# A transformer block on eight cores: GpSimd's rests one step later, its diagonals for the scan, and three stage borders rewritten

## The chip, the cores and the metric

The kernel runs on the 8 cores of one Trainium2 chip. Each core takes 4 of the 32 batch entries and does the whole block on them; nothing is exchanged between cores. The time is that of the slowest core, in microseconds (us), as the device measures it. Before the change the median of three runs is 302.38 us (301.52 to 302.41).

## The reference

`x` is 32 x 64 x 256, the context 32 x 128 x 256. Three sublayers are added to `x` in turn; all is fp32:

```
x = x + xattn(layernorm(x), ctx)   # 16 query heads over 4 key heads of 128, rms-norm and rotation of q and k, softmax over 128 context keys + 64 own, wo
x = x + scan(layernorm(x))         # x_dbl = x W -> low rank dt, B, C (16 states); dt = softplus(...); A = -exp(A_log)
                                   # h = exp(dt A) h + dt B x;  y = C h + D x
x = x + ffn(layernorm(x))          # itself: h = rmsnorm(x); x' = x + causal attention, 16 heads of 128
                                   # then rmsnorm, top 6 of 16 experts (176 wide) by softmax + a shared expert (352 wide)
```

## The kernel before, in words

A core has 256 tokens, as two tiles of 128 tokens (two batch entries each). Matrix products run in three passes of a shorter fp32 form: each operand is split into a high part (ScalarE rounds it, `Weights.round`, line 110) and a rest (operand minus high part, `Weights.rest`, line 115), and TensorE adds high x high, high x rest and rest x high. Weights come in 53 pieces through a ring of 12 slots; VectorE makes the rests of about half of the pieces, GpSimd those in `POOL_RESTS`.

Every engine has its program written out in order, with semaphores between them. A stage is a `Block`; all engines meet at its end.

- Cross-attention (`xa_`, 0 to 117.4 us of the trace): 8 steps, `XA_ORDER`, each one group of four heads on one tile. In `run(s)` TensorE projects for step s + 2 (`project_q`, `project_context`, `project_kv`), turns the softmax's probabilities (`p_turn`, line 837), multiplies them with the values, turns q and k of step s + 1, makes its scores (line 828), and applies `wo`. GpSimd in `run(s)`: it scales the probabilities of the first batch entry (`normalise(s, 0)`, line 719, tile `xa_PR`), issues one table DMA in the first three steps, rotates and scales q and k of step s + 2 (`norms`, lines 704, 699, 712, 699) and makes the rest of the piece in `XA_SPLITS[s][1]`. ScalarE scales the probabilities of the second batch entry. VectorE has its own rests between its rotations and the copy `PT1` (line 619), which the turn of k waits for. `ScanInputs` (`si_`) prepares tile 0 of the scan in the last two steps.
- Scan (`ss_`, 117.7 to 157.1 us): 16 rounds q, each four states on one half of the channels of one tile (8 rounds each). For a round ScalarE makes decays exp(dt A) (4 instructions, line 994); TensorE makes the inputs `BX` as one product of the turned `u` with a 128 x 512 matrix of four diagonals of B (line 1080, `make_input`); VectorE scans (line 1037) and multiplies by C (`read_out`, `ss_cy`, line 1024); GpSimd adds pairs of states (`ss_cs`, line 1063); TensorE adds up (line 1096). The diagonals are made by ScalarE, four instructions for each pair of rounds (line 981). Tile 1's inputs are prepared in between, in the rounds 0 to 6.
- Self-attention (`sa_`, 157.3 to 233.1 us), 16 heads, and mixture of experts (`me_`, 233.4 us to the end), 25 units of 128 rows. Unit i starts with gate and up products (`gates(i)`), from the third on after unit i - 2's gate and product have been read; routing runs beside the first two.

The lines of `run(s)` on GpSimd and of the waits that matter in the scan are:

```
for j in XA_SPLITS[s][1]:          # GpSimd, at the end of run(s)
    w.rest(pool, j)
pe.wait_ge(b_diagonal, q // KD + 1)   # make_input(q), ahead of the product into BX
pe.wait_ge(state_full, q - BB_RING + 1)
```

Of the kernel before, what the change touches and what calls it, by code (L numbers as in the profile page):

```python
# [150 lines left out]
class ScanInputs:  # L151
# [8 lines left out]
    def __init__(self, nc, ctx, X, t, tables):  # L160
# [138 lines left out]
def cross_attention(nc, X, xd, d, w, tables, first):  # L299
# [6 lines left out]
    with ExitStack() as ctx:  # L306
# [95 lines left out]
        def _(act):  # L402
# [67 lines left out]
            def run(s):  # L470
# [457 lines left out]
def selective_scan(nc, X, w, tables, first):  # L928
# [12 lines left out]
    ON_POOL = Q - 2  # L941
    with ExitStack() as ctx:
# [7 lines left out]
        UT, on_diagonal = [sb(f"UT{t}", [P, KD, P]) for t in range(NT)], [sb(f"on_diagonal{t}", [P, DSTATE, P]) for t in range(NT)]  # L950
# [25 lines left out]
        def _(act):  # L976
            def diagonals(q):
                t, _, states = batch(q)
                act.wait_ge(inputs[t].bc_first, 1)
                for n in states:  # L980
                    last = act.activation(on_diagonal[t][:, n, :], ident[:], ACT.Copy, scale=inputs[t].BT[:, n:n + 1])
                last.then_inc(b_diagonal, 1)

            diagonals(0)
            first.keep_u(act, M[0], UT[0])
            act.wait_ge(consts, 1)
            for q in range(Q):
# [19 lines left out]
                if q == 6:  # L1007
# [745 lines left out]
```

## Time and profile before

| | |
|---|---|
| median of three runs | 302.38 us |
| profiled execution, its own time | 301.73 us |
| its span on the slowest core (core 2) | 299.7 us |
| busy: TensorE, VectorE, ScalarE, GpSimd | 261.1, 182.2, 187.8, 145.0 us |
| cross-attention steps 2, 3, 4 on core 2 | about 11.5 us each |
| scan stage, first to last instruction | 117.7 to 157.1 us |

TensorE is busy for 87% of the span. Busy matmuls are modelled, and the share is a mean over stages with different limits, so each stage is read by its own waits: a row of the timeline says how long an engine stood idle before an instruction, and which instruction released it.

### The profile page before, as it was taken

Reading aid. Unit: us, or ns where it says so; the run is one execution under the profiler, and the core shown is the slowest. Engines: PE = TensorE matmul, PEld = TensorE weight load, DVE = VectorE, ACT = ScalarE, POOL = GpSimd, SP = SyncE. Lnnn points to the kernel's source line nnn. Section 1 sums busy time; section 2 is a strip of 40 time slices with the busy share of each in tenths; the row PEclk is TensorE's granted clock in tenths of the full one; section 3 lists DMA queues with packets and bytes.
Section 4 is the critical chain, followed back from the end, with each engine's and each line's share of the span. In section 5 each row is a group of like instructions: output and inputs, shape, how many; then the busy total and the mean of one; then the engine's idle time right before and its main releaser. Section 6 shows DMA issues by size and latency. Waiting matters only on the chain. (4 is left out here: it accounts for less than half of the span.)

```text
span 299.7 us, 5536 instructions; the slowest of 8 cores (296.7 to 299.7 us)
## 1 busy us (share of the span) xinstructions
PE 261.1 (87%) x1902; PEld 234.3 (78%) x1902; DVE 182.2 (61%) x417; ACT 187.8 (63%) x595; POOL 145.0 (48%) x152
## 2 busy tenths in 40 slices
PE   5587988889879696888967999999998799999994
PEld 4476967879769585454547899999997689999993
DVE  3677876666697526688984444434443446776762
ACT  3467997787778475798912466555544476566631
POOL 3387595585674441134410376776556034344342
PEclk9869999999999799999999999999999999999999
DMA  5997962620272021100000203432334415563001
GB/s 143 318 328 259 153 173 72 191 76 0 70 209 73 0 71 37 36 2 0 0 0 3 70 2 79 120 81 93 105 107 137 129 54 163 167 190 116 2 1 35
DMA packets 9883, 28.96 MB, mean 97 GB/s; under 512 B 1184, under 2 KB 2592, under 8 KB 9632
## 3 DMA queue, kind: packets, MB, share of 16 engines
q1 hardware_dynamic: 9024, 26.16, 28.5%
q0 software_dynamic: 688, 2.39, 4.0%
q8 instruction: 15, 0.25, 0.3%
q14 instruction: 12, 0.10, 0.1%
q10 hardware_dynamic: 144, 0.07, 0.1%
HBM read 29.13 MB, written 0.26 MB: 98 GB/s over the span
## 5 line engine op out<-in xcount | busy, mean ns | idle before, releaser
L115 POOL TENSOR_TENSOR w_low<-w_raw,w_high 128x1024 fp32r<-128x1024 f32 (+1 forms) x23 | 51.4, 2234 | 14.7 <-ACT w_high L110 13.6
L110 ACT ACTIVATE w_high<-w_raw 128x1024 fp32r<-128x1024 f32 (+1 forms) x53 | 50.1, 947 | 5.4 <-DMA w_raw<-w_attn_dram 5.4
L1581 POOL TENSOR_TENSOR me_HH<-me_hw,me_HH 128x256 fp32r<-128x256 f32 x25 | 22.2, 888 | 38.1 <-ACT me_HH L1487 38.0
L115 DVE TENSOR_TENSOR w_low<-w_raw,w_high 128x768 fp32r<-128x768 f32 (+1 forms) x30 | 34.1, 1138 | 4.3 <-ACT w_high L110 4.2
L126 PE MATMUL sa_J<-sa_HT,w_high 128*128 128x256 f32 x128 | 24.7, 291 | 0.9 <-DVE sa_HT L1285 0.9
L1319 POOL TENSOR_TENSOR sa_PR<-sa_PR,sa_rinv 128x256 f32<-128x256 f32 x16 | 9.8, 613 | 30.2 <-DVE sa_rinv L1262 30.2
L1037 DVE TENSOR_TENSOR_SCAN ss_state<-ss_decay,ss_BX 128x512 f32<-128x512 f32 x16 | 19.4, 1215 | 5.0 <-ACT ss_decay L994 4.5
L126 PE MATMUL me_ACC<-w_high,me_HH 128*128 128x256 f32 x100 | 22.2, 285 | 0.2
L1487 ACT ACTIVATE me_HH<-me_hw 128x256 fp32r<-128x256 f32 x25 | 10.5, 418 | 18.1 <-DVE me_hw L1552 17.7
L126 PE MATMUL xa_J<-w_high,xa_XT 128*128 128x256 f32 (+1 forms) x60 | 19.6, 379 | 1.5 <-DVE xa_XT L544 0.9
L1063 POOL TENSOR_TENSOR ss_cs<-ss_cy 128x256 f32<-128x256 f32 x14 | 10.2, 725 | 21.9 <-DVE ss_cy L1024 21.8
L126 PEld LDWEIGHTS sa_J<-sa_HT,w_high 128*128 128x128 f32 x128 | 19.5, 189 | 1.1 <-DVE sa_HT L1285 1.1
L1209 ACT ACTIVATE sa_PR<-sa_S,sa_nmax 128x128 f32<-128x128 f32 x32 | 11.5, 363 | 14.1 <-DVE sa_nmax L1257 14.1
L994 ACT ACTIVATE ss_decay<-si_dt,A 128x126 f32<-128x126 f32 x64 | 19.3, 385 | 0.0
L126 PE MATMUL me_G<-me_HT,w_high 128*128 128x256 f32 x100 | 18.8, 281 | 0.4 <-ACT me_sg L1481 0.4
L126 PE MATMUL me_U<-me_HT,w_high 128*128 128x256 f32 x100 | 18.7, 279 | 0.0
L837 PE MATMUL xa_T<-ident,xa_PR 128*128 128x128 f32 x64 | 9.7, 279 | 9.7 <-POOL xa_PR L719 9.7
L1552 DVE TENSOR_TENSOR me_hw<-me_C,me_hu 128x256 f32<-128x256 f32 x22 | 9.3, 425 | 14.4 <-PE me_C L1610 14.3
L126 PE MATMUL sa_J<-sa_HT,w_low 128*128 128x256 f32 x64 | 17.9, 280 | 0.0
L126 PEld LDWEIGHTS me_ACC<-w_high,me_HH 128*128 128x128 f32 x100 | 16.9, 188 | 1.0 <-POOL me_HH L1581 0.5
L704 POOL TENSOR_TENSOR xa_t<-xa_t 128x512 f32<-128x512 f32 x8 | 16.2, 2019 | 3.1 <-DVE xa_t L555 3.0
L699 POOL TENSOR_TENSOR xa_qn<-xa_t,xa_rs 128x512 f32<-128x512 f32 (+1 forms) x16 | 15.2, 948 | 4.9 <-ACT xa_rs L429 3.3
(256 smaller groups left out, 852.4 us busy)
## 6 DMA issues: line engine op xcount, KB each, us to landing
w_raw<-w_attn_dram SPq DMA_DIRECT2D x28, 512.0 KB, 6.0
w_raw<-w_moe_dram SPq DMA_DIRECT2D x25, 384.0 KB, 3.8
sel_e<-sel_e_dram POOLq DMA_DIRECT2D x1, 1408.0 KB, 7.8
sel_bc<-sel_bc_dram POOLq DMA_DIRECT2D x1, 768.0 KB, 10.3
xa_ctx_raw<-ctxT_dram SPq DMA_DIRECT2D x2, 256.0 KB, 9.1
plain<-plain_dram SPq DMA_DIRECT2D x1, 324.0 KB, 17.1
X<-x_dram SPq DMA_DIRECT2D x2, 128.0 KB, 6.4
xa_tab<-rope_norm_dram SPq DMA_DIRECT2D x1, 256.0 KB, 7.8
```

The lines of the kernel that those rows point to most:

```text
L110: act.activation(self.part(HI, j), self.raw(j), ACT.Copy).then_inc(self.rounded, 1)
L115: engine.tensor_tensor(self.part(LO, j), self.raw(j), self.part(HI, j), ALU.subtract).then_inc(self.ready(j)[0], 1)
L126: last = pe.matmul(out, lhs(a), rhs(b), start=start and (a, b) == THREE[0], stop=stop and (a, b) == THREE[-1], **kw)
L699: return pool.tensor_tensor(qn[s % 2][:, heads, :], t1[s % 2][:, heads, :], rs[s % 2][:, heads, None].broadcast_to([P, heads.stop - heads. ...
L704: pool.tensor_tensor(t1[s % 2][:, 0:4, :], t1[s % 2][:, 0:4, :], t2[s % 2][:, 0:4, :], ALU.add).then_inc(t_sum, 1)
L994: last = act.activation(decay[q % DECAY_RING][:, m, :, 1:], inputs[t].dt[:, half, :].rearrange("p (b l) -> p b l", l=LEN)[:, :, 1:], ACT.E ...
L1037: dve.tensor_tensor_scan(state[q % RING][:].rearrange("p m t -> p (m t)"), decay[q % DECAY_RING][:].rearrange("p m b l -> p (m b l)"), BX[ ...
L1063: pool.tensor_tensor(cs[q % RING][:], cy[q % RING][:, 0:2, :], cy[q % RING][:, 2:4, :], ALU.add).then_inc(cs_full, 1)
L1209: last = act.activation(PR[h % 2][:, t, :], S[h % 2][:, t * P:(t + 1) * P], ACT.Exp, bias=nmax[h % 2][:, t:t + 1], accum_out=rsum[h % 2][: ...
L1319: pool.tensor_tensor(PR[h % 2][:], PR[h % 2][:], rinv[h % 2][:, :, None].broadcast_to([P, NT, P]), ALU.mult).then_inc(pr_full, 1)
L1487: act.activation(HH[i % 2][:, HI], hw[i % 2][:], ACT.Copy).then_inc(hh_hi, 1)
L1581: pool.tensor_tensor(HH[i % 2][:, LO], hw[i % 2][:], HH[i % 2][:, HI], ALU.subtract).then_inc(hh_full, 1)
```

## The change

1. GpSimd's rest of the piece in `XA_SPLITS[s][1]` moves from the end of `run(s)` to `run(s + 1)`, behind `normalise(s + 1, 0)` (and the DMA).
2. GpSimd makes all diagonals of B, as one instruction of 128 x 512 for a pair of rounds; the first in the cross-attention stage, the second at the start of the scan, the others behind the state sums 0, 2, 5, 7, 9 and 11. ScalarE makes none. GpSimd also negates A, and ScalarE's exp of A moves from the end of the stage to step 6. Turning `u` of tile 0 moves ahead of the stage's end.
3. In the scan ScalarE makes the decays of rounds 0, 1, 2 in front of tile 1's first copy, and of 3, 4, 5 further ahead of the next ones; VectorE normalises tile 1 behind its first scan; TensorE's turn and expansion for tile 1 move one round back.
4. The sum X2, its squares and the root for the last norm are made in the self-attention stage, tile by tile; the first gate products run their two passes with the high part of the activations ahead of the router's product (line 1631 before), the third behind it.

GpSimd in the cross-attention, from the second half of `norms(3)` (in step 1) to `norms(4)` (in step 2): `xa_qn` is the scaled q or k, `xa_PR` the probabilities. Before:

```order
L699 TENSOR_TENSOR xa_qn<-xa_t,xa_rs 128x384
L115 TENSOR_TENSOR w_low<-w_raw,w_high 128x1024
L719 TENSOR_TENSOR xa_PR<-xa_PR,xa_rinv 128x384
L730 DMA sel_e<-sel_e_dram 128x2816
L704 TENSOR_TENSOR xa_t<-xa_t 128x512
L699 TENSOR_TENSOR xa_qn<-xa_t,xa_rs 128x512
```

And after, the same place:

```order
L707 TENSOR_TENSOR xa_qn<-xa_t,xa_rs 128x384
L727 TENSOR_TENSOR xa_PR<-xa_PR,xa_rinv 128x384
L738 DMA sel_e<-sel_e_dram 128x2816
L115 TENSOR_TENSOR w_low<-w_raw,w_high 128x1024
L712 TENSOR_TENSOR xa_t<-xa_t 128x512
L707 TENSOR_TENSOR xa_qn<-xa_t,xa_rs 128x512
```

The rest has moved from in front of the probabilities and the DMA to behind them, ahead of the next rotation.

GpSimd in the second half of the scan, after: `ss_cs` are the state sums, `si_dt` and `si_u` tile 1's step sizes. Before, these rows are four sums, the two `si_` rows and ten sums.

```order
L1077 TENSOR_TENSOR ss_cs<-ss_cy 128x256
L283 TENSOR_TENSOR si_dt<-si_rz,si_lz 128x256
L285 TENSOR_TENSOR si_u<-si_dt,si_XF 128x256
L1077 TENSOR_TENSOR ss_cs<-ss_cy 128x256 x2
L276 TENSOR_TENSOR ss_on_diagonal<-ident,si_BT 128x512
L1077 TENSOR_TENSOR ss_cs<-ss_cy 128x256 x2
L276 TENSOR_TENSOR ss_on_diagonal<-ident,si_BT 128x512
```

The diagonals of rounds 8 and 9 stand behind the sum of round 5, those of rounds 10 and 11 behind the sum of round 7, and so on to rounds 14 and 15 behind sum 11.

ScalarE at the scan's start, after; before, a group of four diagonals stood ahead of each second group of decays (line 981), and `si_XF` ahead of round 1's decays:

```order
L1006 ACTIVATE ss_decay<-si_dt,A 128x2x63 x12
L206 ACTIVATE si_XF<-ss_M 128x256
L1006 ACTIVATE ss_decay<-si_dt,A 128x2x63 x4
L223 ACTIVATE si_BT<-ss_M 128x16
L224 ACTIVATE si_DL<-ss_M 128x128
L225 ACTIVATE si_BC<-ss_M 32x128
L1006 ACTIVATE ss_decay<-si_dt,A 128x2x63 x8
```

The core of the diff:

```diff
     def diagonals(self, pool, out, states, full):
+        pool.tensor_tensor(out, self.tables["ident"][:][:, None, :].broadcast_to([P, len(states), P]),
+                           self.BT[:, states[0]:states[0] + len(states), None].broadcast_to([P, len(states), P]), ALU.mult).then_inc(full, 1)
@@ GpSimd, cross-attention
                 if s == TILE0_LAST + 1:
                     first.deviation(pool)
+                if s:
+                    for j in XA_SPLITS[s - 1][1]:
+                        w.rest(pool, j)
                 if s + 2 < XA_STEPS:
                     norms(s + 2)
-                for j in XA_SPLITS[s][1]:
-                    w.rest(pool, j)
+            pool.wait_ge(first.bc_first, 1)
+            pool.wait_ge(tables["a_exp"], 1)
+            pool.tensor_scalar(tables["A"][:], tables["A"][:], -1.0, None, ALU.mult).then_inc(tables["a_exp"], 1)
+            first.diagonals(pool, tables["first_diagonal"][:], list(range(WIDE)), tables["b_diagonal"])
@@ TensorE and ScalarE, end of cross-attention
+            pe.wait_ge(first.rz_full, 1)
+            first.turn_u(pe, scan_banks[0])
+            first.keep_u(act, scan_banks[0])
@@ scan
+    DIAGONALS_BEHIND = {0: 4, 2: 6, 5: 8, 7: 10, 9: 12, 11: 14}
...
+                if q in DIAGONALS_BEHIND:
+                    diagonals(DIAGONALS_BEHIND[q])
-                if q % KD == 0 and q + KD < Q and (q + KD) % PER_TILE:
-                    diagonals(q + KD)
-                if q == 0:
+                if q == 2:
                     second.keep(act, M[0])
-                if q == 2:
+                if q == 3:
                     second.low_rank(act, M[1])
-                if q == 4:
+                if q == 5:
                     second.magnitude(act, M[0])
@@ self-attention, end
+            for t in range(NT):
+                act.wait_ge(x2_full, t + 1)
+                last = act.activation(sqs[:, t, :], X2[:, t, :], ACT.Square, scale=DIM ** -0.5, accum_out=msq[:, t:t + 1])
...
+            for t, done in enumerate(((acc_first, 1), (wo_done, HEADS))):
+                dve.wait_ge(*done)
...
@@ experts, TensorE
-            keep_warm(pe, C[1], ident, 6)
+            keep_warm(pe, C[1], ident, 1)
...
+            first_gates(((HI, HI), (LO, HI)), ht_hi)
             pe.wait_ge(xf_full, KD)
...
-            gates(0)
+            first_gates(((HI, LO),), ht_full)
             gates(1)
```

## Rows read from the trace of the kernel before

**Rows 1.** Timeline, TensorE, step 3: start us, us, instruction, idle before and releaser.

```profile
64.81 0.66 PE L837 MATMUL xa_T<-ident,xa_PR 128*128 128x128 f32 x4 [1.26 <-POOL xa_PR L719]
...
68.48 0.38 PE L815 MATMUL xa_T<-ident,xa_qn 128*128 128x128 f32 x2
```

**Rows 2.** Timeline, GpSimd, steps 2 and 3.

```profile
61.57 2.40 POOL L115 TENSOR_TENSOR w_low<-w_raw,w_high 128x1024 fp32r<-128x1024 f32 x1
63.93 0.82 POOL L719 TENSOR_TENSOR xa_PR<-xa_PR,xa_rinv 128x384 f32<-128x384 f32 x1
65.02 2.29 POOL L704 TENSOR_TENSOR xa_t<-xa_t 128x512 f32<-128x512 f32 x1 [0.27 <-DVE xa_t L555]
67.78 1.04 POOL L699 TENSOR_TENSOR xa_qn<-xa_t,xa_rs 128x512 f32<-128x512 f32 x1 [0.47 <-ACT xa_rs L429]
71.73 0.46 POOL L712 TENSOR_TENSOR xa_t<-xa_t 128x128 f32<-128x128 f32 x1 [2.91 <-DVE xa_t L555]
```

**Rows 3.** Timeline, VectorE, step 3.

```profile
62.17 0.17 DVE L586 RECIPROCAL xa_rinv<-xa_rsum 128x2 f32<-128x2 f32 x1 [0.51 <-ACT xa_PR L457]
...
64.95 1.22 DVE L115 TENSOR_TENSOR w_low<-w_raw,w_high 128x1024 fp32r<-128x1024 f32 x1
67.38 0.69 DVE L619 COPY xa_PT<-xa_T 128x512 f32<-128x512 f32 x1 [1.20 <-PE xa_T L837]
```

**Rows 4.** Timeline, VectorE, step 1, and step 4's end.

```profile
38.37 0.17 DVE L586 RECIPROCAL xa_rinv<-xa_rsum 128x2 f32<-128x2 f32 x1 [0.52 <-ACT xa_PR L457]
...
41.16 3.46 DVE L115 TENSOR_TENSOR w_low<-w_raw,w_high 128x1024 fp32r<-128x1024 f32 x2
...
84.65 2.68 DVE L601 TENSOR_SCALAR diag<-ident,plain 128x128 f32<-128x128 f32 x2
```

**Rows 5.** Timeline, GpSimd, steps 1 and 4.

```profile
40.89 0.60 POOL L730 DMA_DIRECT2D smask_r<-smask_dram  x1
...
84.65 2.40 POOL L115 TENSOR_TENSOR w_low<-w_raw,w_high 128x1024 fp32r<-128x1024 f32 x1
```

**Rows 6.** Timeline, TensorE, steps 1, 5 and 6.

```profile
45.36 0.41 PE L815 MATMUL xa_T<-ident,xa_qn 128*128 128x128 f32 x2 [0.53 <-DVE xa_PT L619]
...
88.36 0.66 PE L837 MATMUL xa_T<-ident,xa_PR 128*128 128x128 f32 x4 [1.72 <-POOL xa_PR L719]
...
99.86 1.10 PE L837 MATMUL xa_T<-ident,xa_PR 128*128 128x128 f32 x8 [2.60 <-POOL xa_PR L719]
```

**Rows 7.** Timeline, VectorE, step 6; then one window (PEclk third from the end).

```profile
100.06 1.24 DVE L115 TENSOR_TENSOR w_low<-w_raw,w_high 128x1024 fp32r<-128x1024 f32 x1 [0.81 <-ACT w_high L110]
...
101.82 0.40 DVE L196 TENSOR_SCALAR si_xn<-X,si_mv,si_rstd 128x256 f32<-128x256 f32 x1
...
102.00:103.00 1.00, 1.00 (x3) 0.76 (x3) 0.22 (x1) 0.58 (x1) 0.00 (x0) 0.50 0.00 0
```

**Rows 8.** Timeline, scan: ScalarE's diagonals, TensorE's input product, VectorE's scans, GpSimd's sum.

```profile
117.78 1.28 ACT L981 ACTIVATE ss_on_diagonal<-ident,si_BT 128x128 f32<-128x128 f32 x4 [2.37 <-PEq L306]
...
137.22 1.12 PE L1080 MATMUL ss_BX<-ss_on_diagonal,ss_UT 128*128 128x512 f32 x2 [0.47 <-ACT ss_UT L272]
...
120.61 1.22 DVE L1037 TENSOR_TENSOR_SCAN ss_state<-ss_decay,ss_BX 128x512 f32<-128x512 f32 x1 [0.51 <-PE ss_BX L1080]
...
140.07 1.21 DVE L1037 TENSOR_TENSOR_SCAN ss_state<-ss_decay,ss_BX 128x512 f32<-128x512 f32 x1
...
152.25 1.21 DVE L1037 TENSOR_TENSOR_SCAN ss_state<-ss_decay,ss_BX 128x512 f32<-128x512 f32 x1
...
141.95 0.73 POOL L1063 TENSOR_TENSOR ss_cs<-ss_cy 128x256 f32<-128x256 f32 x1 [0.98 <-DVE ss_cy L1024]
```

**Rows 9.** Timeline, border to the experts: VectorE, then TensorE.

```profile
234.97 0.62 DVE L1504 TENSOR_SCALAR me_xn<-X,me_rr 128x256 f32<-128x256 f32 x2 [1.84 <-ACT me_rr L1467]
...
237.45 1.06 PE L1631 MATMUL me_C<-plain,me_XF 128*128 128x16 f32 x8 [0.47 <-DVE me_XF L1507]
...
241.85 0.47 PE L126 MATMUL me_G<-me_HT,w_high 128*128 128x256 f32 x2 [0.41 <-ACT me_sg L1481]
```

More of the change, by code:

```diff
@@ L949, in selective_scan @@
         state, cy = ([sb(f"{n}{j}", [P, WIDE, P]) for j in range(RING)] for n in ("state", "cy"))
-        UT, on_diagonal = [sb(f"UT{t}", [P, KD, P]) for t in range(NT)], [sb(f"on_diagonal{t}", [P, DSTATE, P]) for t in range(NT)]
+        on_diagonal = {j: sb(f"on_diagonal{j}", [P, WIDE, P]) for j in range(1, Q // KD)}
+        on_diagonal[0] = tables["first_diagonal"]
         cs = [sb(f"cs{j}", [P, 2, P]) for j in range(RING)]
@@ L976, in _ @@
         def _(act):
[L977 to L986, printed above, removed]
+            act.wait_ge(tables["a_exp"], 2)
             for q in range(Q):
@@ L1006, in _ @@
                     second.logarithm(act)
-                if q == 6:
-                    diagonals(PER_TILE)
-                    second.keep_u(act, M[1], UT[1])
+                if q == 7:
+                    second.keep_u(act, M[1])
         @block.vector
@@ L1040, in _ @@
                     read_out(q - 1)
+                else:
+                    second.normalise(dve)
                 if q == 3:
@@ L1053, in _, with diagonals @@
         def _(pool):
+            def diagonals(q):
+                t, _, states = batch(q)
+                pool.wait_ge(inputs[t].bc_first, 1)
+                inputs[t].diagonals(pool, on_diagonal[q // KD][:], states, b_diagonal)
             second.constants(pool)
+            diagonals(KD)
             second.deviation(pool)
@@ L1074, in make_input @@
             def make_input(q):
-                t, half, states = batch(q)
+                t, half, _ = batch(q)
                 pe.wait_ge(b_diagonal, q // KD + 1)
@@ L1101, in _ @@
             pe.wait_ge(tables["diag_full"], 1)
-            first.turn_u(pe, M[0])
-            for q in range(2):
-                spread_c(q)
             pe.wait_ge(first.xf_full, 2)
@@ L1107, in _ @@
                 make_input(q)
-            second.turn(pe, M[0])
+            for q in range(2):
+                spread_c(q)
             skip(0)
@@ L1118, in _ @@
                     add_up(q - 2)
+                if q == 0:
+                    second.turn(pe, M[0])
                 if q == 1:
                     second.project(pe, M[1])
-                if q == 2:
+                if q == 3:
                     second.expand(pe, M[0])
@@ L1398, in _ @@
             output(HEADS - 1)
+            keep_warm(pe, S[1], ident, 5)
 def mixture_of_experts(nc, X, X2, d, out, w, tables):
@@ L1603, in gates, with first_gates @@
                     mm.then_inc(full, 1)
+            def first_gates(passes, parts):
+                pe.wait_ge(parts, KD)
+                for which, (bank, full) in enumerate(((G, G_full), (U, U_full))):
+                    for a, b in passes:
+                        for c in range(KD):
+                            at = (which * KD + c) * P
+                            mm = pe.matmul(bank[0][:, 0:TOKENS], w.part(a, ME_FIRST)[:, at:at + P], HT[:, b, c, :],
+                                           start=(a, b, c) == (HI, HI, 0), stop=(a, b, c) == (HI, LO, KD - 1), skip_group_check=True)
+                    if (HI, LO) in passes:
+                        mm.then_inc(full, 1)
             def spread(i):
@@ L1627, in _ @@
             keep_warm(pe, C[1], ident, 4)
+            pe.wait_ge(*w.ready(ME_FIRST))
+            first_gates(((HI, HI), (LO, HI)), ht_hi)
             pe.wait_ge(xf_full, KD)
```

61 lines of the change are left out of this document (32 added, 29 removed).

## The prediction

> **What bounds the kernel now.** I read the chain that ended last first: it reaches back only to the squares at 233.4 us, because all engines meet at the end of each stage. So a stage is worth what its own last wait is worth, and the timeline of each engine is the view for it.
>
> Cross-attention: TensorE is busy, but in each of the steps 1 to 7 it waits for GpSimd's scaled probabilities. In step 3 the wait is 1.26 us, ending at 64.81 [rows 1]. GpSimd starts them at 63.93 because it makes a weight rest of 2.40 us from 61.57 on [rows 2]; the reciprocal that they need was ready at 62.34 [rows 3]. Later in the step GpSimd stands idle for 2.91 us [rows 2]: there is room for the rest.
>
> A second fact decides what the move is worth. VectorE's two small products with the identity begin at 84.65, with a GpSimd rest of 2.40 us, and take 2.68 us [rows 4, 5]; they end 0.28 us behind it. GpSimd's addition at 65.02 takes 2.29 us [rows 2], beside a VectorE rest that ends at 66.17 [rows 3]: 1.15 us of waiting, 1.14 of work. In step 1 two VectorE rests take 3.46 us where one takes 1.22 [rows 3, 4]. So where both read two tiles in the scratch memory, one waits for the whole of the other's instruction. VectorE's work on the accumulators shows no such thing.
> The Trainium skill says the same (SBUF — State Buffer, "SBUF: two separate sides"): the port pair shared by VectorE and GpSimd is an exclusive lock, and whoever starts first keeps it for the instruction. By that rule the rest, in its new place, blocks VectorE; the trace agrees at the places above.
>
> Scan: from scan 8 (140.07) to scan 15 (152.25) rounds follow at 1.74 us, 3.48 a pair [rows 8]; ScalarE with decays and diagonals fills the pair, VectorE nearly does. From the first instruction (117.78) to scan 15 it is 34.5 us.
>
> **Cross-attention, by steps.** Step 3 after: probabilities 62.4 to 63.2, so TensorE's turn no longer waits; it comes 1.4 us earlier, at about 63.4, when its projection is done. GpSimd's rest then holds 63.2 to 65.6. VectorE's own rest, ready at 64.95 [rows 3], is held to 65.6 and ends at 66.8; the copy behind it (0.69) ends at 67.45. The turn of k needs that copy and could have come at 68.48 - 1.41 = 67.07 [rows 1], so TensorE waits 0.4 us there. Everything behind (values, scores, maxima, exps, reciprocal) follows the turn of k: the step gains 68.48 - 67.45 = 1.0 us. Step 4 likewise, 1.0.
> Step 2: the table DMA (0.60 us of GpSimd's queue [rows 5]) now stands ahead of the rest too, so VectorE's rest is held 0.6 us longer: gain 0.4.
> Step 1: the reciprocal is ready at 38.54; probabilities to 39.4, DMA to 40.0, rest to 42.4. VectorE's first rest (ready at 41.16) runs 42.4 to 43.6; GpSimd's addition, waiting since 42.4, takes the turn as it did before (1.15), and the second rest runs to 45.9, the copy to 46.55. The turn of k was at 45.36 [rows 6]: this step loses 1.2 us.
> Step 5: the wait was 1.72 [rows 6], 0.46 more than usual, because of the identity products held by the rest. That goes too: 1.5.
> Step 6: TensorE waited 2.60 us [rows 6]. The probabilities come 1.5 us earlier, but the turn of q behind them waits for ScalarE's rounding and copy, and VectorE's rest starts at 100.06 [rows 7], just ahead of GpSimd's (after its root, about 100.2). GpSimd's rest then runs 101.3 to 103.65, and tile 0's normalisation on VectorE (101.82 before [rows 7]) waits until then; TensorE's turn of it waits for that. I take 0.5 for step 6. Step 7 gains 0.4 more, less 0.2 for the exp of A ahead of ScalarE's exps. At the stage's end turning and copying u is added behind the step sizes: about 0.3 later than the border would be. Steps 6 and 7 with the border: 0.4.
> Sum: -1.2 + 0.4 + 1.0 + 1.0 + 1.5 + 0.4 = 3.1 us gained. Bounds: without the holds each of steps 1 to 5 would gain 1.26 to 1.72, 7 us in all; with twice the holds about 1.
>
> **Scan.** ScalarE loses 32 instructions in 8 groups (1.28 us the first [rows 8]), and u is turned already: the first scan, 2.83 us behind the first instruction, comes at about 1.4 (four decays about as long as four diagonals, the input product 1.12 plus 0.2 at the start). A gain of 1.4. ScalarE then makes decays 0 to 2 in one go, and the stalls ahead of scans 1 and 3 shrink. Tile 1's chain is the next thing late: project, low rank, expand (now one round later on TensorE), magnitude, exp, log stand ahead of decay 6. Walking through the orders I get scan 6 at 14.4 us behind the stage's first instruction; scan 8 could follow at 17.9, where it was 22.3 [rows 8].
> Now the diagonals. GpSimd's product of 128 x 512 is not in the trace. Nearest: the scaling of 128 x 512 with one broadcast operand, 1.04 us, and the same size with two full operands, 1.14 [rows 2]; above, 1.20, half of the rest's 2.40 for 1024 [rows 2]; below, 0.73, the price of a sum of 256 [rows 8]. I take 1.04.
> The diagonals of rounds 8, 9 stand behind sum 5. A sum starts 1.88 us after the next scan has started (140.07 to 141.95 [rows 8]) and takes 0.73. So from scan 6: 1.88 + 0.70 (sum) + 1.04 (diagonals) + 0.05 + 1.12 (input product) + 0.05 = 4.8 us until scan 8 can start, where 3.48 is wanted. The same loop closes for scans 10, 12 and 14: sum 7, 9, 11, diagonals, product. Each pair takes 4.8. Before, the product for scan 10 was long there, since ScalarE made its diagonals rounds ahead. So scan 14 comes at 14.4 + 4 x 4.8 = 33.6, scan 15 at 35.4, against 34.5 before: the scan stage is 0.9 us slower, although 4.4 us were in hand at scan 8. Bounds: diagonals at 0.73: -0.3; at 1.20: +1.5; diagonals never last: scan 6 + 9 x 1.74 = 30.1, a gain of 4.4.
>
> **Border to the experts.** The squares begin while the second tile is added, and the root is done before the engines meet: the normalisation, which waited 1.84 us for it [rows 9], comes 0.4 earlier. The first gates' eight products (the router's eight records take 1.06 with their fill [rows 9]; I take 0.95) stand ahead of the router's, which began at 237.45 released by VectorE [rows 9]: with 0.4 gained it could start at 237.05 and starts at 237.6. Routing on VectorE hangs on it and releases the third unit's gates at 241.85 [rows 9]; TensorE's own work before them only turns a wait of 0.41 into one of 1.5. Net +0.1 (from -0.4, the product order costing nothing, to +0.5).
>
> **Sum.** 301.73 is the profiled execution's own time (span 299.7 and 2.0 around it): 301.73 - 3.1 + 0.9 + 0.1 = 299.6. The median before, 302.38, lies 0.65 above that execution, which would make 300.3 of it; I say 299.8. About 0.3% (0.9 us) is what a measurement can tell from no change: faster means below 301.5, slower above 303.3.
>
> **Rivals.**
> - The forecast: waits for probabilities go, VectorE's rests are held, the diagonals set the pace from scan 6 on. 298 to 301.4. Chance 0.5.
> - The diagonals are not last: if they cost so little, or TensorE has so much in hand, that scans 8 to 15 keep 1.74, the time is 299.8 - 0.9 - 4.4 = 294.5; with part of it 297. For it: GpSimd idles 1 us before each sum [rows 8]. Against: the order puts them behind a sum that itself needs the scan before. 0.17.
> - The hold is short or falls elsewhere: steps 1 to 5 gain 7 us rather than 2.7, 295.5. For it: the holds are read from four places only. Against: they fit to 0.1 us each. 0.1.
> - Slower: TensorE's clock. Before, after waits of 2.60 us and little work, the window at 102 us shows a granted clock of 0.50, the lower of the two levels (1.2 GHz) [rows 6, 7]. In the scan TensorE would now wait 1.3 us in each of four pairs. At the lower level the input product takes 2.2 us instead of 1.12, and the loop 5.9: 4 x 1.1 = 4.4 us more, 304.2. It decides once the waits in the scan come as long as in step 6. Against: of the waits before only the longest has it behind it, and 1.3 us is half of that. 0.12.
> - Little of it happens: the steps give what the scan takes, 301.7. 0.11.
>
> **Chances.** Faster: 0.5 x 0.93 + 0.17 + 0.1 = 0.735. Within 0.3%: 0.035 + 0.11 = 0.145. Slower: 0.12. The range for 8 in 10 reaches into the second and third case and to the doubtful edge of no change: 295 to 302.3.
>
> **What would show it.** In the changed trace: no wait for `xa_PR` in steps 1 to 5, but GpSimd's rest directly behind it, VectorE's rest of 1.8 us beside it, and the turn of k waiting for `xa_PT`; step 1 longer than before. In the scan: the wait ahead of scans 8, 10, 12, 14 is for the input product, which waits for GpSimd's diagonals; pairs of 4.8 us. Router product not before 237.4 minus the shift. Wrong if pairs are 3.5 us, if VectorE's rest keeps 1.2 us beside GpSimd's, or if the clock falls in the scan.

## The result and the profile after

The changed kernel takes 305.56 us (median of 5 runs, 304.08 to 306.01) against 302.38: ratio 1.009, 95% interval 1.007 to 1.012. It is slower by 0.9%, which is clear of the 0.3% that a measurement can tell from no change; the prediction said 299.8 us, 295.0 to 302.3. The profiled execution took 305.58 us, its slowest core (7) has a span of 303.8 us, and the mean granted clocks of the cores are 0.966 to 0.987 (0.983 to 0.994 before).

Four landmarks cut the span: the first turn of probabilities, scan 0, scan 15, the end. Medians over the eight cores, us; the last two kernels are experiments told below.

| stretch | before | after | diagonals earlier | both edits, 32 bytes |
|---|---|---|---|---|
| start to first turn of probabilities | 29.1 | 29.9 | 29.3 | 29.1 |
| to scan 0 (cross-attention) | 91.05 | 89.97 | 89.1 | 85.0 |
| scan 0 to scan 15 | 31.65 | 33.84 | 27.48 | 27.49 |
| scan 15 to the end | 147.2 | 148.4 | 149.05 | 146.95 |

TensorE in steps 1 to 4, after, core 7 (start us, us, instruction, idle before and its releaser):

```profile
48.10 0.66 PE L829 MATMUL xa_T<-ident,xa_qn 128*128 128x128 f32 x2 [3.26 <-DVE xa_PT L627]
57.50 0.60 PE L851 MATMUL xa_T<-ident,xa_PR 128*128 128x128 f32 x4
62.37 0.41 PE L829 MATMUL xa_T<-ident,xa_qn 128*128 128x128 f32 x2 [1.09 <-DVE xa_PT L627]
68.86 0.60 PE L851 MATMUL xa_T<-ident,xa_PR 128*128 128x128 f32 x4
72.90 0.41 PE L829 MATMUL xa_T<-ident,xa_qn 128*128 128x128 f32 x2 [0.27 <-DVE xa_PT L627]
```

The waits for GpSimd's `xa_PR` ([rows 1]: 1.26) are gone, and the wait moved to the turn of k, for VectorE's copy, as forecast. But step 1's is 3.26 us. GpSimd beside it, steps 1 and 3:

```profile
40.03 0.60 POOL L738 DMA_DIRECT2D smask_r<-smask_dram  x1
40.65 2.41 POOL L115 TENSOR_TENSOR w_low<-w_raw,w_high 128x1024 fp32r<-128x1024 f32 x1
43.01 1.28 POOL L712 TENSOR_TENSOR xa_t<-xa_t 128x512 f32<-128x512 f32 x1
44.88 1.40 POOL L707 TENSOR_TENSOR xa_qn<-xa_t,xa_rs 128x512 f32<-128x512 f32 x1 [0.59 <-ACT xa_rs L434]
...
68.67 2.40 POOL L115 TENSOR_TENSOR w_low<-w_raw,w_high 128x1024 fp32r<-128x1024 f32 x1
71.03 2.25 POOL L712 TENSOR_TENSOR xa_t<-xa_t 128x512 f32<-128x512 f32 x1
```

and VectorE:

```profile
41.81 5.55 DVE L115 TENSOR_TENSOR w_low<-w_raw,w_high 128x1024 fp32r<-128x1024 f32 x2
47.28 0.68 DVE L627 COPY xa_PT<-xa_T 128x512 f32<-128x512 f32 x1
58.97 2.65 DVE L115 TENSOR_TENSOR w_low<-w_raw,w_high 128x1024 fp32r<-128x1024 f32 x1
...
70.43 1.72 DVE L115 TENSOR_TENSOR w_low<-w_raw,w_high 128x1024 fp32r<-128x1024 f32 x1
```

In step 3 all is as forecast: VectorE's rest, ready at 70.43, gets the port when GpSimd's rest ends and is done at 72.15; GpSimd's addition waits (2.25 us for 1.28 of work). In step 1 the addition takes 1.28 at once, although VectorE's rest has been waiting since 41.81: GpSimd went first twice in a row. So the first of VectorE's two rests starts only at about 44.2, and the two take 5.55 us where [rows 4] had 3.46.

TensorE's clock behind the 3.26 us wait (windows; PEclk is third from the end):

```profile
46.00:47.00 1.00, 0.00 (x0) 0.00 (x0) 1.00 (x1) 0.07 (x1) 0.27 (x1) 1.00 0.00 0
48.00:50.00 2.00, 1.90 (x6) 1.71 (x7) 0.85 (x2) 0.00 (x0) 0.00 (x0) 0.50 0.00 0
50.00:54.00 4.00, 4.00 (x17) 3.86 (x15) 2.18 (x7) 2.41 (x6) 0.82 (x2) 0.50 0.11 26
136.00:139.00 3.00, 2.67 (x8) 1.49 (x9) 0.67 (x2) 3.00 (x12) 0.94 (x2) 0.51 0.00 0
160.00:163.00 3.00, 3.00 (x14) 3.00 (x15) 2.30 (x9) 0.89 (x4) 0.04 (x2) 0.50 0.03 5
```

0.50 is the lower level (1.2 GHz). It follows the wait in step 1, the wait ahead of scan 8 (on all eight cores; on core 5 it costs nothing, since it comes with the scan itself), and on this core the border to self-attention. The cores tell its price: in step 1 cores 2 and 3 kept 1.00 and took 14.3 us from one turn of the probabilities to the next, five others 15.8 to 16.0, core 7 17.25 (12.25 before). The fall in step 6 ([rows 7]), which all eight cores had before, is left on five of them.

The scan: GpSimd, TensorE's input products and VectorE's scans around scans 8 and 10.

```profile
134.50 0.72 POOL L1077 TENSOR_TENSOR ss_cs<-ss_cy 128x256 f32<-128x256 f32 x1 [0.88 <-DVE ss_cy L1031]
135.19 1.04 POOL L276 TENSOR_TENSOR ss_on_diagonal<-ident,si_BT 128x512 f32<-128x512 f32 x1
...
140.35 0.72 POOL L1077 TENSOR_TENSOR ss_cs<-ss_cy 128x256 f32<-128x256 f32 x1 [3.41 <-DVE ss_cy L1031]
141.03 1.03 POOL L276 TENSOR_TENSOR ss_on_diagonal<-ident,si_BT 128x512 f32<-128x512 f32 x1
...
136.33 2.05 PE L1096 MATMUL ss_BX<-ss_on_diagonal,si_UT 128*128 128x512 f32 x2 [2.44 <-issue]
142.12 1.13 PE L1096 MATMUL ss_BX<-ss_on_diagonal,si_UT 128*128 128x512 f32 x2 [0.85 <-POOL ss_on_diagonal L276]
...
138.47 1.22 DVE L1043 TENSOR_TENSOR_SCAN ss_state<-ss_decay,ss_BX 128x512 f32<-128x512 f32 x1 [2.33 <-ACT ss_decay L1006]
143.34 1.22 DVE L1043 TENSOR_TENSOR_SCAN ss_state<-ss_decay,ss_BX 128x512 f32<-128x512 f32 x1 [0.90 <-ACT ss_decay L1006]
148.22 1.22 DVE L1043 TENSOR_TENSOR_SCAN ss_state<-ss_decay,ss_BX 128x512 f32<-128x512 f32 x1 [1.36 <-issue]
```

The diagonals take 1.04 us, as taken, and scans 8, 10, 12 follow at 4.87 us, 4.8 forecast. The releaser "ScalarE decay" is nominal: that decay had long been done, the product at 142.12 ended last. At scan 8 the product takes 2.05 us, because the clock fell in the wait ahead of it; from scan 6 to scan 8 it is 5.83 us on this core.

Border to the experts (VectorE, then TensorE), against [rows 9]:

```profile
235.44 0.76 DVE L1337 TENSOR_TENSOR X<-sa_ACC,X 128x256 f32<-128x256 f32 x2 [0.49 <-PE sa_ACC L126]
237.68 0.70 DVE L1526 TENSOR_SCALAR me_xn<-X,me_rr 128x256 f32<-128x256 f32 x2 [1.48 <-PEq L1152]
...
240.81 0.96 PE L1665 MATMUL me_C<-plain,me_XF 128*128 128x16 f32 x8
245.10 0.47 PE L126 MATMUL me_G<-me_HT,w_high 128*128 128x256 f32 x2 [1.33 <-ACT me_sg L1503]
```

From the addition to the normalisation it is 2.24 us (2.60 before), from there to the router 3.13 (2.48 before).

And something that no step of the prediction had. The experts' second product and its weight loads, before and then after (core 0; count | busy, mean ns | idle):

```profile
L126 PE MATMUL me_ACC<-w_high,me_HH 128*128 128x256 f32 x100 | 22.2, 285 | 0.2
L126 PEld LDWEIGHTS me_ACC<-w_low,me_HH 128*128 128x128 f32 x50 | 9.4, 188 | 0.0
```

```profile
L126 PE MATMUL me_ACC<-w_high,me_HH 128*128 128x256 f32 x100 | 22.5, 288 | 0.2
L126 PEld LDWEIGHTS me_ACC<-w_low,me_HH 128*128 128x128 f32 x50 | 9.6, 192 | 0.0
```

The same products of the same shape take 1% longer and the weight loads 2% longer, on every core, at a granted clock of 1.00.

### The profile page after: what moved, and what is told of

Read it like the earlier page. It is cut to its first block and busy times, and to the rows that moved or that the text cites. A ratio compares the mean times of both kernels' runs of the same rounds, so it can differ in the third digit from the quotient of the medians.

```text
span 303.8 us, 5512 instructions; the slowest of 8 cores (299.6 to 303.8 us)
## 1 busy us (share of the span) xinstructions
PE 265.3 (87%) x1902; PEld 240.1 (79%) x1902; DVE 185.6 (61%) x416; ACT 178.6 (59%) x563; POOL 154.6 (51%) x160
## 5 line engine op out<-in xcount | busy, mean ns | idle before, releaser
L115 POOL TENSOR_TENSOR w_low<-w_raw,w_high 128x1024 fp32r<-128x1024 f32 (+1 forms) x23 | 52.4, 2279 | 7.2 <-ACT w_high L110 6.2
L115 DVE TENSOR_TENSOR w_low<-w_raw,w_high 128x768 fp32r<-128x768 f32 (+1 forms) x30 | 38.3, 1280 | 3.6 <-ACT w_high L110 3.5
L1509 ACT ACTIVATE me_HH<-me_hw 128x256 fp32r<-128x256 f32 x25 | 10.5, 418 | 19.1 <-DVE me_hw L1574 18.7
L126 PE MATMUL xa_J<-w_high,xa_XT 128*128 128x256 f32 (+1 forms) x60 | 20.3, 389 | 1.5 <-DVE xa_XT L552 0.9
L1096 PE MATMUL ss_BX<-ss_on_diagonal,si_UT 128*128 128x512 f32 x28 | 15.7, 646 | 6.2 <-POOL ss_on_diagonal L276 3.7
L1227 ACT ACTIVATE sa_PR<-sa_S,sa_nmax 128x128 f32<-128x128 f32 x32 | 11.5, 363 | 14.1 <-DVE sa_nmax L1283 14.1
L1283 DVE TENSOR_REDUCE sa_nmax<-sa_S 128x2 f32<-128x256 f32 x16 | 6.8, 425 | 17.5 <-PE sa_S L1378 17.5
L707 POOL TENSOR_TENSOR xa_qn<-xa_t,xa_rs 128x512 f32<-128x512 f32 (+1 forms) x16 | 15.9, 994 | 2.9 <-ACT xa_rs L434 0.9
```

The costliest lines, as they stand in the source:

```text
L115: engine.tensor_tensor(self.part(LO, j), self.raw(j), self.part(HI, j), ALU.subtract).then_inc(self.ready(j)[0], 1)
L126: last = pe.matmul(out, lhs(a), rhs(b), start=start and (a, b) == THREE[0], stop=stop and (a, b) == THREE[-1], **kw)
L707: return pool.tensor_tensor(qn[s % 2][:, heads, :], t1[s % 2][:, heads, :], rs[s % 2][:, heads, None].broadcast_to([P, heads.stop - heads. ...
L1096: pe.matmul(BX[q % BB_RING][:, :], inputs[t].UT[:, half, :], on_diagonal[q // KD][:], start=True, stop=True).then_inc(bx_full, 1)
L1227: last = act.activation(PR[h % 2][:, t, :], S[h % 2][:, t * P:(t + 1) * P], ACT.Exp, bias=nmax[h % 2][:, t:t + 1], accum_out=rsum[h % 2][: ...
L1509: act.activation(HH[i % 2][:, HI], hw[i % 2][:], ACT.Copy).then_inc(hh_hi, 1)
```

## The experiments

**Parts alone.** e1 puts GpSimd's rests back in their own step; e2 is the kernel before with the rests moved and nothing else.

```diff
-                if s:
-                    for j in XA_SPLITS[s - 1][1]:
-                        w.rest(pool, j)
                 if s + 2 < XA_STEPS:
                     norms(s + 2)
+                for j in XA_SPLITS[s][1]:
+                    w.rest(pool, j)
```

> The changed kernel with GpSimd's weight rests where they were, at the end of their own step behind the norms; all else as changed. Theory A (three separate losses: step 1's held port and the clock fall behind it, the scan's closed loop, and products 1 to 2% longer from the scan on): turns of the probabilities again 11.5 and 12.3 us apart in steps 0 and 1, and 11.55 in steps 2 to 4; scan 0 to scan 15 still 33.8 to 34.3 us against 31.65 before; time 0.5 to 1.5 us above the kernel before. Theory B (the loss lies in cross-attention alone and what follows is its consequence): scan 0 to 15 falls back towards 32 us and the time comes to the one of before or below it, 301 to 302.4. Theory C (the longer products, 288 ns against 285 in the experts, belong to the code behind the scan, not to cross-attention): they stay at 288.

Measured: 305.20 us, ratio 1.010 (1.007 to 1.013). Turns of the probabilities 11.5, 12.25 and 11.55 us apart again, scan 0 to 15 33.34 us on the seven cores whose clock did not fall ahead of scan 8; the products stay at 288. The two losses outside cross-attention are confirmed, but I expected 0.5 to 1.5 us and it is 2.9: from scan 15 on it is 149.0 us, 1.8 more than before, 1.4 of it in the experts and 0.5 in self-attention, at whose border the clock here fell on all eight cores.

> The kernel before with only GpSimd's weight rests moved behind the next step's first normalisation. Theory A: step 1 lasts 14.3 us on cores whose clock stays up and about 16 where it falls (12.25 before), step 2 11.4 to 12.4 (11.55), steps 3 to 5 10.5 each; so cross-attention as a whole gains 0.5 to 2 us and the time is 300.5 to 302. Rival: without the other edits the hold in step 1 stays below 1.5 us, cross-attention gains the 3 us that I forecast, and the time is 299.3. For the products in the experts: 285 ns as before if the border or the scan's new tiles made them longer, 288 if moved rests did.

Measured: 301.97 us, ratio 0.9995 (0.998 to 1.001); products 285. Step 1 takes 14.3, 15.9 or 17.2 us, steps 3 to 5 10.4 to 10.6. So the moved rests alone bring nothing, not 3.1 us; the first two steps with them lose what the others gain.

**The scan's loop.** e3 puts the diagonals of each pair behind an earlier sum, all but the first by one.

```diff
-    DIAGONALS_BEHIND = {0: 4, 2: 6, 5: 8, 7: 10, 9: 12, 11: 14}
+    DIAGONALS_BEHIND = {0: 4, 1: 6, 4: 8, 6: 10, 8: 12, 10: 14}
```

> The changed kernel with the diagonals of scans 6, 8, 10, 12 and 14 on GpSimd one sum earlier (behind sums 1, 4, 6, 8 and 10), all else as changed. Theory A (closed loop sum, diagonals, input product): the product no longer waits for diagonals from scan 10 on, pairs go back from 4.87 to 3.5 us, TensorE does not stand 2.7 us idle ahead of scan 8, so its clock stays up; scan 0 to 15 falls from 33.9 to 29.5 to 31 us, the time by 3 to 4.4 us to 301.2 to 302.6. Rival (GpSimd's port or the length of the product itself sets the pairs): pairs stay over 4.2 us and the time gains less than 1.5 us.

Measured: 298.90 us, ratio 0.989 (0.984 to 0.993), 6.7 us under the changed kernel. VectorE's scans 8 to 11 there (core 3):

```profile
135.29 1.21 DVE L1043 TENSOR_TENSOR_SCAN ss_state<-ss_decay,ss_BX 128x512 f32<-128x512 f32 x1
137.00 1.21 DVE L1043 TENSOR_TENSOR_SCAN ss_state<-ss_decay,ss_BX 128x512 f32<-128x512 f32 x1
138.71 1.21 DVE L1043 TENSOR_TENSOR_SCAN ss_state<-ss_decay,ss_BX 128x512 f32<-128x512 f32 x1
140.41 1.21 DVE L1043 TENSOR_TENSOR_SCAN ss_state<-ss_decay,ss_BX 128x512 f32<-128x512 f32 x1
```

Rounds follow at 1.71 us, the clock no longer falls ahead of scan 8 on any core, and scan 0 to 15 takes 27.48 us, better than I expected (29.5). The loop was the whole cost of the scan part. Behind it the clock falls at the border to self-attention on five cores, which is in the 149.05 us of the table.

**Who gets the port next.** In steps 1 and 2 GpSimd went twice in a row, in steps 3 to 5 not. Steps 0 to 2 have a table DMA ahead of the rest. e4 issues it at the end of the step, e5 ahead of the probabilities.

```diff
                 normalise(s, 0)
-                if s < len(CONVERTED_TABLES):
-                    table, source = CONVERTED_TABLES[s]
-                    pool.dma_start(tables[table][:], d[source]).then_inc(tables["converted_in"], 16)
...
                 if s + 2 < XA_STEPS:
                     norms(s + 2)
+                if s < len(CONVERTED_TABLES):
+                    table, source = CONVERTED_TABLES[s]
+                    pool.dma_start(tables[table][:], d[source]).then_inc(tables["converted_in"], 16)
```

> The changed kernel with GpSimd's table DMA of steps 0 to 2 issued at the end of the step, behind rest and norms, rather than between the probabilities and the rest. It moves the rest 0.6 us earlier. Theory A (the port goes to whichever instruction waits and GpSimd's next is always first in steps 1 and 2): the two rests of VectorE in step 1 shrink from 5.55 us by 0.6 only, the first gets its turn behind GpSimd's addition. Theory B (the DMA ahead of the rest is what makes GpSimd keep the port, since in steps 3 to 5, without a DMA, VectorE got it): GpSimd's addition in steps 1 and 2 takes 2.3 us instead of 1.27, VectorE's rest in step 2 1.7 us instead of 3.55, and the two in step 1 about 4.3. By A the kernel gains 0.6 to 1 us, by B 2 to 4 us with the clock fall in step 1 gone.

Measured: 299.95 us, ratio 0.9925 (0.990 to 0.995), 5.6 us under the changed kernel. VectorE's rests take 3.95 us in step 1 and 1.73 in step 2 on every core; steps 1 and 2 take 12.75 and 10.5 us, with no fall of the clock. GpSimd's rest and addition in step 2, then VectorE's rests in steps 1 and 2 (core 2):

```profile
52.06 2.40 POOL L115 TENSOR_TENSOR w_low<-w_raw,w_high 128x1024 fp32r<-128x1024 f32 x1
54.42 2.25 POOL L712 TENSOR_TENSOR xa_t<-xa_t 128x512 f32<-128x512 f32 x1
...
41.04 3.95 DVE L115 TENSOR_TENSOR w_low<-w_raw,w_high 128x1024 fp32r<-128x1024 f32 x2
53.80 1.74 DVE L115 TENSOR_TENSOR w_low<-w_raw,w_high 128x1024 fp32r<-128x1024 f32 x1
```

> The changed kernel with GpSimd's table DMA of steps 0 to 2 ahead of the probabilities of the step, in GpSimd's idle time, so that the rest starts right behind the probabilities as it does with the DMA at the step's end, but with a DMA still two instructions ahead of it. Theory A (timing: GpSimd loses the port when its rest ends 0.6 us after VectorE's rest became ready, and keeps it at 0.3 or 1.2 us): addition of 2.24 us in steps 1 and 2, VectorE's rests 3.95 and 1.73, as with the DMA at the end; time near 300. Theory B (the DMA command itself is what makes GpSimd keep the port): addition 1.27, VectorE's rest in step 2 3.0 us, two rests in step 1 5.0; time near 303 to 305.

Measured: 299.73 us, ratio 0.9915 (0.989 to 0.994): addition 2.25, rests 3.95 and 1.73. A DMA two instructions ahead, which ended 1.07 us before the rest began (core 0), does no harm. But e4 and e5 also moved the rest 0.6 us, so time and DMA were not yet told apart. e9 and e13 do that, on the kernel with both edits (e8 below), with small additions of 128x1 as delay.

```diff
+                if s == 3:                                # in e13 alone: the third table
+                    table, source = CONVERTED_TABLES[2]
+                    pool.dma_start(tables[table][:], d[source]).then_inc(tables["converted_in"], 16)
+                for n in range({2: 9, 4: 5}.get(s, 0)):   # in e9 {2: 1, 3: 2, 4: 3}
+                    pool.tensor_tensor(filler[:, 9 * (s == 4) + n:9 * (s == 4) + n + 1], mhalf[:, 0:1], mhalf[:, 0:1], ALU.add)
                 if s:
                     for j in XA_SPLITS[s - 1][1]:
                         w.rest(pool, j)
```

> The kernel with both edits and the 32 bytes, with one, two and three additions of 128x1 (about 0.27 us each from start to start, results unused) on GpSimd between the probabilities and the rest in steps 2, 3 and 4. VectorE's rest, ready at the same place, has then waited about 0.87, 1.14 and 1.41 us when GpSimd's rest ends, where the port went to VectorE at 0.6 and stayed with GpSimd at 0.3 and 1.2. Theory A (the distance in time decides, not a DMA command): in at least one of steps 3 and 4 GpSimd's addition takes 1.27 us and VectorE's rest 3.3 us or more, and it says on which side 0.87 lies; the time rises by 1 to 2.5 us over 291.7. Theory B (only steps with a DMA command ahead of the rest go wrong): the addition takes 2.25 us in all three steps and VectorE's rest 2.0, 2.3 and 2.6 us; the time rises by 0.8 us.

Measured: 292.81 us. An addition cost 0.13 us, not 0.27, so VectorE's waits were only about 0.7, 0.8 and 0.9 us, short of the disputed 1.2; VectorE got the port each time (rests of 1.88, 2.02 and 2.15 us). Inconclusive.

> The kernel with both edits and the 32 bytes, with nine small additions (0.13 us each, results unused) on GpSimd ahead of the rest in step 2, five in step 4, and the third table DMA (0.60 us) directly ahead of the rest in step 3. VectorE's rest has then waited about 1.8, 1.3 and 1.2 us when GpSimd's rest ends. Theory A (the distance in time decides): all three steps show GpSimd's addition at 1.27 us and VectorE's rest at 3.5 us or more. Theory B (a DMA command directly ahead of the rest decides): only step 3 does (VectorE's rest 3.5 us), while in steps 2 and 4 the addition takes 2.25 us and VectorE's rest about 3.0 and 2.4 us.

Measured: 297.22 us. GpSimd, steps 2 and 3 (core 0), and VectorE's rests beside them:

```profile
52.63 1.35 POOL L743 TENSOR_TENSOR xa_filler<-xa_mhalf 128x1 f32<-128x1 f32 x9
53.94 2.37 POOL L115 TENSOR_TENSOR w_low<-w_raw,w_high 128x1024 fp32r<-128x1024 f32 x1
56.27 2.25 POOL L713 TENSOR_TENSOR xa_t<-xa_t 128x512 f32<-128x512 f32 x1
...
64.43 0.60 POOL L741 DMA_DIRECT2D sel_e<-sel_e_dram  x1
65.06 2.41 POOL L115 TENSOR_TENSOR w_low<-w_raw,w_high 128x1024 fp32r<-128x1024 f32 x1
67.42 1.27 POOL L713 TENSOR_TENSOR xa_t<-xa_t 128x512 f32<-128x512 f32 x1
...
54.37 3.02 DVE L115 TENSOR_TENSOR w_low<-w_raw,w_high 128x1024 fp32r<-128x1024 f32 x1
66.21 3.58 DVE L115 TENSOR_TENSOR w_low<-w_raw,w_high 128x1024 fp32r<-128x1024 f32 x1
```

With 1.35 us of small additions VectorE waits 1.8 us and still goes next (3.02 us for its rest, the addition waits: 2.25). With the 0.60 us DMA it waits 1.2 us and GpSimd goes first (addition 1.27, rest 3.58). So it is on all eight cores, and step 4 (five additions, GpSimd's addition 2.25 us) agrees with step 2. The changed kernel has it too: behind the DMA command GpSimd went first after VectorE had waited 1.2 us, and on cores 0 and 7 in step 2 after only 0.3 us. So the DMA command directly ahead decides it, not how long VectorE has waited. Whether a DMA command that ends a few tenths of a us earlier, with another instruction between, would do the same is not shown, and neither is why it has this effect.

**The clock in step 1.** e6 and e10 put products of the identity with itself on TensorE ahead of the turn of k.

```diff
+                if s == 1:
+                    keep_warm(pe, J[refill(pe, j_use["kv", s + 2], J_act, J_dve)], ident, 24)   # e10: 11
                 if s + 1 < XA_STEPS:
                     k_turn(s + 1)
```

> The changed kernel with 24 products of the identity with itself (128x128, into the projection bank that is free then) on TensorE in step 1 ahead of the turn of k, where it waits 3.26 us. They compute nothing that is used. Theory A (half of step 1's loss is TensorE's clock, which falls behind the long wait): the granted clock stays at 1.00 between 45 and 55 us on all cores, step 1 takes 14.3 us instead of 15.9 to 17.2, VectorE's two rests keep their 5.55 us; the time falls by 1 to 1.7 us (303.8 to 304.6), less if the fall comes later instead. Rival (the step is long through the held port alone): the step keeps its 15.9 us and the time stays at 305.6.

Measured: 306.14 us, ratio 1.0125. The 24 products were 48 records of 5.5 us in all and held the turn of k themselves; the clock stayed at 1.00, step 1 took 16.24 us. A badly sized experiment, and it settles nothing on the time.

> The changed kernel with 11 products of the identity with itself (22 records, some 2.5 us) on TensorE ahead of the turn of k in step 1; 24 of them were too many: they ran 5.5 us and held the turn of k back by 2 us themselves. Theory A (behind the 3.26 us wait the fall of the clock costs 1.6 to 2.9 us of step 1): the turn of k comes when VectorE's copy is done, step 1 takes 14.3 us on every core and the clock there stays at 1.00; but the fall may come in a later step, as it did in step 2 with 24, so the time is 303.5 to 305.6. Rival: step 1 keeps 15.9 us.

Measured: 304.10 us, ratio 1.006 (1.004 to 1.008), 1.5 under the changed kernel; by the ratios it is 1.0, and their intervals (1.007 to 1.012 for the changed kernel) overlap, so a gain in the time is not shown. The steps show what happened. Step 1 takes 14.3 us on all eight cores; on five the clock then falls in step 2. So the port costs step 1 2.1 us and the clock 1.6 on most cores, part of which moves elsewhere when it is held up.

**Both edits, and 32 bytes.** e7 joins e3 and e4. The change also put new tiles ahead of those of self-attention and the experts. By the sizes of the tiles in the two programs, each counted in whole units of 32 bytes (no trace shows addresses), these lay 32 bytes past a multiple of 64 before, and on multiples of 64 after. e8 adds a tile of 32 bytes ahead of them.

```diff
+        sb("pad", [P, 8])
         tables.update({"sqs": sb("sqs", [P, NT, DIM]), "msq": sb("msq", [P, NT]), "me_rr": sb("me_rr", [P, NT]), "me_eps": sb("me_eps", [P, NT]),
```

> The changed kernel with the table DMAs at the end of steps 0 to 2 and the diagonals one sum earlier. Theory A (the two losses are separate): the gains of 5.6 us and 6.6 us add up, 305.6 - 12.2 = 293.3. Rival (part of each gain is the same clock fall or an overlap at the border): 295 or more.

> As the kernel with both edits, with an unused tile of 32 bytes a partition ahead of the tiles of self-attention and the experts, so that their tiles (rounded tokens, attention outputs, hidden units) lie again at 32 bytes past a multiple of 64, as in the kernel before, where the change put them on multiples of 64. Theory A (the 1 to 2% longer products behind the scan, 288 ns against 285 and weight loads 192 against 188, come from where these tiles lie): the products of the experts fall back to 285 and 188 and the time by 1.0 to 1.5 us against the kernel with both edits, to 292. Rival (they come from something else, as the order of instructions): 288 stays and the time is the same within 0.5 us.

Measured: e7 293.03 us, ratio 0.970 (0.968 to 0.972), products 288: the gains add up. e8 291.67 us, ratio 0.965 (0.963 to 0.967):

```profile
L126 PE MATMUL me_ACC<-w_high,me_HH 128*128 128x256 f32 x100 | 22.2, 285 | 0.2
L126 PEld LDWEIGHTS me_ACC<-w_low,me_HH 128*128 128x128 f32 x50 | 9.4, 188 | 0.0
```

Nothing but addresses differs, and 1.4 us are back. In the traces the gain lies in the experts: from the addition at the border to the end it is 67.2 us in e8 and 68.8 in e7 (medians over the cores; 67.0 before, 68.4 after the change), while scan 15 to that addition differs by 0.2. Which product is slower depends on its tiles: the one into `sa_ACC` from the high parts of the weights took 285 ns before and 281 to 282 after.

**Smaller terms.** On e8, e11 puts the router's products ahead of the first gates again, e12 VectorE's second rest of step 1 behind its copy of the probabilities, e14 both.

```diff
-            pe.wait_ge(*w.ready(ME_FIRST))
-            first_gates(((HI, HI), (LO, HI)), ht_hi)
             pe.wait_ge(xf_full, KD)
...
             mm.then_inc(C_full, 1)
+            pe.wait_ge(*w.ready(ME_FIRST))
+            first_gates(((HI, HI), (LO, HI)), ht_hi)
```

```diff
-                for j in XA_SPLITS[s][0]:
+                for j in XA_SPLITS[s][0][:1]:
                     w.rest(dve, j)
...
                 if s + 2 < XA_STEPS:
                     project_context(s + 2)
+                for j in XA_SPLITS[s][0][1:]:
+                    w.rest(dve, j)
```

> The kernel with both edits and the 32 bytes, with the router's eight products ahead of the first gates' eight again. Theory (the border's two parts of my prediction: the earlier root gains 0.4 us, the gates ahead of the router cost 0.5): the router's products start 0.6 us earlier, as soon as VectorE's XF is there, the gates of the third unit come 0.5 to 0.6 us earlier, the time is 0.3 to 0.6 us lower than 291.7. Rival (ScalarE's table load or the first gates themselves set the third unit's gates): no change within 0.2 us, or slower by up to 0.5 us because the first gates' products then end later.

Measured: 291.26 us, ratio 0.964 (0.9615 to 0.967). On core 0 the router starts at 226.52 rather than 227.17, the third unit's gates at 230.92 rather than 231.46: 0.5 us, and 0.4 in the time, though the interval overlaps that of e8.

> The kernel with both edits and the 32 bytes, with VectorE's second rest of step 1 behind its copy of the probabilities and the context's part instead of ahead of the copy. Theory (the held port is paid only as far as VectorE's copy for TensorE stands behind it): VectorE's first rest ends as in the other steps after 1.73 us, the turn of k comes some 1.2 to 2 us earlier, step 1 takes 11 to 11.7 us instead of 12.75, the time falls by 1 to 1.7 us to 290.0 to 290.7. Rival (the second rest now delays the copy of k and the maxima behind it by the same): step 1 keeps 12.5 us or more and the time stays at 291.7.

Measured: 290.97 us, ratio 0.963 (0.960 to 0.966). The first rest takes 1.74 us and the turn of k comes 1.8 us earlier, but step 1 is only 0.6 shorter (12.13): the copy of k now stands behind the second rest. Step 2 gains another 0.4 (10.16 against 10.54). The interval of the time overlaps that of e8 here too.

> The kernel with both edits and the 32 bytes, the second rest of step 1 behind the copy, and the router's products ahead of the first gates. If the two gains of 0.7 and 0.4 us add up: 290.5. Rival: the later rest gains nothing beside the earlier router, 291.

Measured: 290.77 us, ratio 0.9615 (0.960 to 0.963). The best kernel here, 3.9% under the kernel before; that the two small gains add up is not shown (290.5 expected, 290.97 with one alone).

## Why the prediction was wrong

Its steps, by the landmarks and the turns of k (core 2, where the clock stayed up in steps 1 and 2). The forecast missed by 5.8 us, and the step that failed is who gets the port behind GpSimd's rest in steps 1 and 2, with TensorE's clock behind it:

- **Waits for the probabilities go: right.** Steps 3, 4 and 5 gain 1.02, 1.00 and 1.49 us (forecast 1.0, 1.0, 1.5); steps 6 and 7 with the border 0.6 (0.4).
- **Step 1, mis-sized: this term failed.** Forecast loss 1.2, measured 2.1 at the turn of k, because I let VectorE go first when GpSimd's rest ends. None of [rows 1] to [rows 9] shows both engines waiting for the port behind a GpSimd rest; the later steps, without a DMA directly ahead of the rest, do go as I assumed.
- **Step 2, wrong sign.** Forecast +0.4, measured -0.8, for the same reason: I counted the DMA's 0.60 us but not that GpSimd's addition goes first behind it. The Trainium skill (SBUF — State Buffer, "SBUF: two separate sides") says that whoever starts first on the port shared by VectorE and GpSimd gets it for the whole instruction. Every row here agrees on the hold (2.40 us of rest, 1.28 of addition). That a waiting VectorE is next was my own step, and after a DMA command it was not (the addition at 43.01).
- **TensorE's clock in step 1, missed.** I had the clock as a rival for the scan only, though [rows 6, 7] show what follows a 2.60 us wait; a wait of more than 3 us in step 1 followed from my own numbers once the hold was right. Step 1 lost another 1.6 us on five cores and 2.9 on core 7; less at scan 0, since step 2 is then held less. Together: cross-attention to scan 0 gained 1.1 us rather than 3.1 + 1.4 = 4.5. This is the larger half of the miss.
- **Scan: right in size, in part by luck.** Diagonals 1.04 us (1.04), pairs 4.87 (4.8), scan 0 1.57 us behind the stage's first instruction (1.4), scan 0 to 15 33.84 against 31.65, +2.2 (forecast 2.3). That e3 restores 1.71 us a round shows that the loop did it. The fall ahead of scan 8 (2.05 us for its product) was the slower rival in one place of its four; the other pairs kept the full clock. I had named the clock falling in the scan as a sign of being wrong. Two errors nearly cancel here: scan 6 came 13.7 us behind the stage's first instruction (14.4), and the way from it to scan 8 took 5.3 to 5.8 us on seven cores and 4.9 on core 5 (4.8). Where the clock stayed up (e1, seven cores) scan 0 to 15 is 33.34, +1.7. Without the loop a pair takes 3.42 (3.48).
- **Border to the experts: right.** The root came 0.36 us earlier (0.4), the router's products 0.65 later against the normalisation (0.5); from the addition to the third unit's gates 9.68 us against 9.48, medians over the cores, +0.2 (+0.1).
- **Addresses, missed entirely.** The change adds tiles, and I took the products of the stages behind as fixed. They cost 1.4 us (e8 against e7). From scan 15 to the end the time grew by 1.2: 1.4 in the experts, 0.2 of it the border's, and 0.2 less in self-attention.
- **Not explained:** the first turn of probabilities came 0.8 us later (29.1 to 29.9), ahead of all that the change touches. The thirteen experiments built on the changed kernel have 28.2 to 29.6 there, so I put it down to that execution.

Sum: -1.1 + 2.2 + 1.2 + 0.8 = 3.1, where the medians differ by 3.2. That agreement is closer than the working deserves: the 0.8 is not shown to belong to the change, and the time is that of the slowest core, where the landmarks are medians over all. Of the rivals the slower one named a real mechanism, mostly in the wrong place; "little of it happens" is what e2 shows for cross-attention alone.

## What to carry to other kernels

Where an instruction moves beside another engine's use of the shared port, read who goes next in a place with the same instruction directly ahead of it, a DMA command above all, and keep such a command from standing directly ahead of a long GpSimd instruction. A wait that grows past what is in the trace has a second price, the clock of TensorE behind it: look for the longest wait that the new order makes, in every stage. A producer queued behind work that depends on its own consumer closes a loop, so issue it a round earlier; and when tiles are added, compare the mean times of untouched products first.

## What the runs showed of the hardware that I had not expected

- GpSimd keeps the shared port for its next instruction, past a waiting VectorE, when a DMA command stands directly ahead of its current one: steps 1 and 2 of the changed kernel and step 3 of e13, on all eight cores, after VectorE had waited 0.3 to 1.2 us. In the other steps VectorE went next, after waits of 0.3 to 1.8 us.
- 32 bytes of address change a 128x256 product by 3 to 4 ns and a weight load from 188 to 192 ns, 1.4 us of the whole time. The Trainium skill (SBUF — State Buffer, "SBUF: two separate sides") says that TensorE never waits for another engine at its ports. The difference here goes with the address alone, on every core, which does not speak against it; no run here tests it.
- Keeping TensorE busy in a wait may do no more than put the fall of the clock off: in e10 it came in the next step on five of eight cores, in e6 on four.
